# A shared expert's up weights loaded one stage earlier, and six row scatters issued one stage later

**Profile.** How to read it: one execution, slowest core, us unless ns; L and a number is a source line. 1 busy time by engine, 2 the same in 40 slices (tenths; PEclk the granted TensorE clock), 3 DMA queues, 4 the chain that set the end, 5 groups by cost and what they waited for, 6 DMA issues and landing times. The chain is left out here.

```text
span 3005.4 us, 64776 instructions
## 1 busy us (share of the span) xinstructions
PE 2605.2 (87%) x19820; PEld 2191.9 (73%) x19821; DVE 1955.8 (65%) x6103; ACT 1548.9 (52%) x4636; POOL 916.9 (31%) x820
## 2 busy tenths in 40 slices
PE   6984986699996699999967589999999989799996
PEld 5762554566664599999955489999999988467774
DVE  5667323688785688878872467777777788445554
ACT  5885221699995555555562344444444544223332
POOL 2110786201101422222216511111111145536664
PEclk9996755799998799999989799999999999899998
DMA  6003456899501111111114533233323244756776
GB/s 195 2 2 126 88 94 127 286 361 340 178 2 45 63 36 54 36 46 35 36 71 142 180 97 102 85 103 102 102 85 101 82 131 135 323 110 115 117 117 156
DMA packets 241444, 346.39 MB, mean 115 GB/s; under 512 B 30592, under 2 KB 208312, under 8 KB 238112
## 3 DMA queue, kind: packets, MB, share of 16 engines
q1 hardware_dynamic: 202208, 282.08, 29.0%
q0 software_dynamic: 38976, 61.11, 11.0%
HBM read 108.56 MB, written 150.64 MB: 86 GB/s over the span
## 5 line engine op out<-in xcount | busy, mean ns | idle before, releaser
L666 PE MATMUL bank<-norm_t_high,w 128*128 128x256 f32 (+1 forms) x2176 | 444.9, 286 | 8.3 <-DVE w L865 8.3
L830 ACT ACTIVATE probs<-bank,neg_max 128x256 f32<-128x256 f32 (+1 forms) x512 | 224.9, 444 | 404.3 <-DVE inv L946 395.6
L1269 ACT ACTIVATE probs<-neg_scores,bound 128x256 f32<-128x256 f32 (+1 forms) x768 | 366.8, 485 | 3.7 <-DVE bound L1340 3.3
L666 PEld LDWEIGHTS bank<-norm_t_high,w 128*128 128x128 f32 x2176 | 361.7, 193 | 9.1 <-issue 9.1
L666 PE MATMUL bank<-norm_t_low,w 128*128 128x256 f32 (+1 forms) x1088 | 309.2, 284 | 0.0
L1340 DVE CUSTOM_DVE_ANT_0 neg_scores<-bank,table 128x256 f32<-128x256 f32 (+1 forms) x768 | 261.7, 397 | 63.4 <-PE bank L1181 63.4
L981 POOL TENSOR_TENSOR summed<-turned 128x512 f32<-128x512 f32 x64 | 82.5, 1289 | 612.7 <-DVE turned L897 603.0
L3017 POOL DMA_INDIRECT sums<-norm_ffn x127 | 197.4, 1554 | 156.5 <-ACT norm_ffn L2914 141.1
L726 PE MATMUL bank<-k,q 128*128 128x256 f32 (+1 forms) x1536 | 244.3, 295 | 0.0
L952 DVE SCALAR_TENSOR_TENSOR x_sb<-bank,inv,x_sb 128x256 f32<-128x256 f32 (+1 forms) x512 | 224.3, 480 | 28.9 <-DVE inv L946 18.7
L838 ACT ACTIVATE probs_t<-bank 128x384 fp32r<-128x384 f32 (+1 forms) x256 | 139.7, 546 | 198.9 <-PE bank L736 198.7
(11 more groups left out here) (439 smaller groups left out, 6040.5 us busy)
## 6 DMA issues: line engine op xcount, KB each, us to landing
rows<-blank SPq DMA_DIRECT2D x1, 77976.0 KB, 241.2
z<-norm_t_high SPq DMA_DIRECT2D x96, 256.0 KB, 2.5
z<-norm_t_low SPq DMA_DIRECT2D x96, 256.0 KB, 2.5
norm_ffn<-rows SPq DMA_DIRECT2D x127, 152.0 KB, 2.6
weights<-in_experts SPq DMA_DIRECT2D x1, 17024.0 KB, 49.2
q_turned<-halves SPq DMA_DIRECT2D x256, 64.0 KB, 2.0
k_turned<-halves SPq DMA_DIRECT2D x256, 64.0 KB, 2.0
rows<-in_attention SPq DMA_DIRECT2D x7, 1280.0 KB, 6.5
```

The lines of the kernel that those rows point to most:

```text
L666: ins = nc.tensor.matmul(out, stationary(a), moving(c), start=(kt == 0 and m == 0), stop=(kt == n - 1 and m == 2))
L830: ins = nc.scalar.activation(probs[j % 2][:, t, 0:width], s_bank[j % 2][:, score_columns(causal, t)], ACT.Exp, bias=neg_max[j % 2][:, t:t ...
L1269: ins = nc.scalar.activation(probs[q % 2][g][:, t, 0:width], neg_scores[g][:, t, 0:width], ACT.Exp, bias=bound[q % 2][:, g, t:t + 1], scal ...
```

**Starting point.**

- median of 3 runs: 3003.29 us (3003.15 to 3003.52)
- the profiled execution: 3007.2 us
- its span: 3005.4 us
- mean granted clock of TensorE: 0.92 of full speed
- PE busy: 2605.2 us (87%)
- DVE busy: 1955.8 us (65%)
- ACT busy: 1548.9 us (52%)
- POOL busy: 916.9 us (31%)

**Task.**

```python
def _L3_ffn_ref(hidden_states, gate_w, w_gate, w_up, w_down, sw_gate, sw_up, sw_down):
    ...
    x = hidden_states.reshape(-1, H)
    scores = jax.nn.sigmoid(x @ gate_w)
    ...
    _, selected_experts = jax.lax.top_k(masked_scores, K)
    weights = jnp.take_along_axis(original_scores, selected_experts, axis=-1)
    weights = weights / jnp.sum(weights, axis=-1, keepdims=True)
    ...
    g = jax.lax.ragged_dot(xs, w_gate, group_sizes)
    u = jax.lax.ragged_dot(xs, w_up, group_sizes)
    d = jax.lax.ragged_dot(jax.nn.silu(g) * u, w_down, group_sizes)
    out = d[unsort_idx].reshape(T, K, H)
    expert_out = jnp.sum(out * weights[..., None], axis=1)
    shared = jax.nn.silu(x @ sw_gate) * (x @ sw_up) @ sw_down
    return (expert_out + shared).reshape(B, S, H)
```

**Patch.** The shared expert's weights are split. The up part (768 KB) gets a buffer that lives from the attention on and is loaded in the normalisation stage ahead of the last attention; the down part (384 KB) is loaded in `routed_stage`, behind the small tables and ahead of the experts' weights. GpSimd leaves out the scatters of the attention's last two slots (six scatters, all of batch 5) and issues them at the beginning of `routed_stage`. The first five tiles of rows are loaded as soon as their places are known and the last chunk's first block is being reached, ahead of the last load of experts' weights, and TensorE's wait for those weights moves from the first transpose to the first expert's up matmul.

```diff
@@ norm_stage of the last attention
-                   + ([(staged_last, w_in[G - 1], last_w_loaded)] + dispatch.early_loads if dispatch else []), measured=measured, normed=normed)
+                   + ([(staged_last, w_in[G - 1], last_w_loaded)] + dispatch.early_loads + dispatch.late_loads if dispatch else []), measured=measured, normed=normed)
@@ GpSimd in the attention
                 over_slots(pool, piece, none, none, none, none, begin=late_begin,
-                           end=lambda s: dispatch.pool_end(pool, s))
+                           end=lambda s: dispatch.pool_end(pool, s) if s < dispatch.SLOTS * B - dispatch.HELD else None)
@@ class Dispatch
+    HELD = 2
...
+        self.shared = sb("shared_up", [P, cfg.shared_ups])
...
+        self.late_loads = [(self.shared[:], shared_in[:, 0:cfg.shared_ups], self.shared_loaded)]
@@ routed_stage
+    EARLY_ROWS = (TILES * P - 512) // ROW
...
-        shared = st.sb("shared", [P, shared_width])
+        downs = st.sb("shared_down", [P, cfg.shared_downs])
...
-                sp.dma_start(shared[:], shared_in).then_inc(shared_loaded, 16)
                 for target, source in TABLES:
                     sp.dma_start(target[:], source).then_inc(tables_loaded, 16)
+                sp.dma_start(downs[:], shared_in[:, cfg.shared_ups:]).then_inc(downs_loaded, 16)
                 load_weights(0, rows_at)
                 for n in (2, 3):
                     sp.wait_ge(dispatch.sent[n], all_sent(n))
                     load_weights(batch_rows(Dispatch.SENT[n - 1]), batch_rows(Dispatch.SENT[n]))
...
                 sp.wait_ge(s_y_done, 2 * (CHUNKS - 1))
                 load_weights(rows_at, rows_at + SB * CHUNK)
+                sp.wait_ge(expert_ready, 1)
+                sp.wait_ge(s_up_done, (CHUNKS - 1) * SB)
+                for e in range(EARLY_ROWS):
+                    load_rows(e)
                 sp.wait_ge(s_y_done, 2 * CHUNKS)
                 load_weights(rows_at + SB * CHUNK, batch_rows(Dispatch.SENT[1]))
-                sp.wait_ge(expert_ready, 1)
-                for e in range(NT):
+                for e in range(EARLY_ROWS, NT):
                     if e >= RING:
                         sp.wait_ge(added[(e - RING) % SUMS], landed(e - RING))
-                    at = sp.value_load(place_at[0:1, e:e + 1], min_val=0, max_val=E * cfg.room)
-                    sp.dma_start(tile_rows[e % RING], scratch.rows[bass.ds(at, P), :]).then_inc(row_loaded[e % RING], 16)
+                    load_rows(e)
...
                 def transpose_rows(e):
-                    if e == 0:
-                        pe.wait_ge(expert_ready, 1)
-                        pe.wait_ge(zeroed, 1)
-                        pe.wait_ge(weights_loaded, 16 * WEIGHT_LOADS)
...
                 def up(e):
+                    if e == 0:
+                        pe.wait_ge(expert_ready, 1)
+                        pe.wait_ge(zeroed, 1)
+                        pe.wait_ge(weights_loaded, 16 * WEIGHT_LOADS)
...
             def _(pool):
-                for s in range(FIRST, LAST + 4):
-                    dispatch.pool_begin(pool, s)
+                for s in range(FIRST - Dispatch.HELD, LAST + 4):
+                    if s >= FIRST:
+                        dispatch.pool_begin(pool, s)
                     dispatch.pool_end(pool, s)
```

More of the change, by code:

```diff
@@ L2360, in __init__ @@
         self.id_at, self.gates_at = self.row - 1, C
-        self.room = TILES * P
+        self.room, self.shared_ups, self.shared_downs = TILES * P, -(-shared // P) * 2 * KT * P, -(-shared // P) * C
         assert self.row == BLANK
@@ L2402, with __init__ @@
     SENT = (4, 6, 7, 8)
-    def __init__(self, core, cfg, scratch, stack, rows_stack, router_in, earlier_in, base_in, token_in):
+    HELD = 2
+    def __init__(self, core, cfg, scratch, stack, rows_stack, router_in, earlier_in, base_in, token_in, shared_in):
         nc = core.nc
@@ L2444, in __init__ @@
         self.count = 0
+        self.shared_loaded = sem("shared_loaded")
         self.early_loads = [(self.router_w[:], router_in, self.loaded), (self.base[:], base_in, self.loaded),
                             (self.token[:], token_in, self.loaded), (self.earlier[:], earlier_in, self.loaded)]
+        self.late_loads = [(self.shared[:], shared_in[:, 0:cfg.shared_ups], self.shared_loaded)]
     def batch_at(self, s, step):
@@ L2679, in routed_stage @@
     PER_CHUNK = B // CHUNKS
-    shared_down_at = SB * 2 * KT * P
-    shared_width = shared_down_at + SB * C
     s_gate_bank, s_up_bank = bank[2:4], (bank[0], bank[5])
@@ L2731, in routed_stage @@
         assert free.at <= KT * TILES * P
-        again = Arena(shared, 0)
+        again = Arena(dispatch.shared, 0)
         x_t = [again.take(P, [KT, P]) for _ in range(2)]
+        hidden = [again.take(P, [KL * P]) for _ in range(2)]
         acted = [again.take(P, [H]) for _ in range(2)]
-        hidden = [again.take(P, [KL * P]) for _ in range(2)]
+        assert again.at <= cfg.shared_ups
+        again = Arena(downs, 0)
         hidden_t = [again.take(P, [KL, P]) for _ in range(2)]
-        assert again.at <= shared_width
+        assert again.at <= cfg.shared_downs
         room = Arena(weights, rows_at)
@@ L2746, in routed_stage @@
         over, tiles_of, past = st.sb("over", [E, TILES]), st.sb("tiles_of", [E, 1]), st.sb("past", [E, 1])
-        iota, expert_of = st.sb("iota", [P, E]), st.sb("expert_of", [P, NT])
-        place = st.sb("place", [1, NT])
-        expert_at, place_at = st.sb("expert_at", [1, NT], I32), st.sb("place_at", [1, NT], I32)
+        iota, expert_of, place = st.sb("iota", [P, E]), st.sb("expert_of", [P, NT])[:], st.sb("place", [1, NT])[:]
+        expert_at, place_at = st.sb("expert_at", [1, NT], I32)[:], st.sb("place_at", [1, NT], I32)[:]
         picked = st.sb("picked", [P, E])
         gate = st.sb("gate", [P, RING])
-        shared_loaded, tables_loaded, weights_loaded = st.sem("shared_loaded"), st.sem("tables_loaded"), st.sem("weights_loaded")
+        tables_loaded, weights_loaded, downs_loaded = st.sem("tables_loaded"), st.sem("weights_loaded"), st.sem("downs_loaded")
         chain, ready, counts_done, tiles_ready, past_done = st.sem("chain"), st.sem("ready"), st.sem("counts_done"), st.sem("tiles_ready"), st.sem("past_done")
@@ L2782, in _, with load_rows @@
                     load_weights(batch_rows(Dispatch.SENT[n - 1]), batch_rows(Dispatch.SENT[n]))
+                def load_rows(e):
+                    at = sp.value_load(place_at[0:1, e:e + 1], min_val=0, max_val=E * cfg.room)
+                    sp.dma_start(tile_rows[e % RING], scratch.rows[bass.ds(at, P), :]).then_inc(row_loaded[e % RING], 16)
                 sp.wait_ge(s_y_done, 2 * (CHUNKS - 1))
                 load_weights(rows_at, rows_at + SB * CHUNK)
+                sp.wait_ge(expert_ready, 1)
+                sp.wait_ge(s_up_done, (CHUNKS - 1) * SB)
+                for e in range(EARLY_ROWS):
+                    load_rows(e)
                 sp.wait_ge(s_y_done, 2 * CHUNKS)
                 load_weights(rows_at + SB * CHUNK, batch_rows(Dispatch.SENT[1]))
-                sp.wait_ge(expert_ready, 1)
-                for e in range(NT):
+                for e in range(EARLY_ROWS, NT):
                     if e >= RING:
                         sp.wait_ge(added[(e - RING) % SUMS], landed(e - RING))
-                    at = sp.value_load(place_at[0:1, e:e + 1], min_val=0, max_val=E * cfg.room)
-                    sp.dma_start(tile_rows[e % RING], scratch.rows[bass.ds(at, P), :]).then_inc(row_loaded[e % RING], 16)
+                    load_rows(e)
                 sp.wait_ge(y_done, NT)
@@ L2823, in shared_up @@
                     if m == 0:
-                        pe.wait_ge(shared_loaded, 16)
+                        pe.wait_ge(dispatch.shared_loaded, 16)
                     if k == 0:
@@ L2831, in shared_up @@
                             at = ((k * 2 + u) * KT + kt) * P
-                            ins = nc.tensor.matmul(to[m % 2][:], shared[:, at:at + P], dispatch.norm_kt[:, kt, tokens],
+                            ins = nc.tensor.matmul(to[m % 2][:], dispatch.shared[:, at:at + P], dispatch.norm_kt[:, kt, tokens],
                                                    start=(kt == 0), stop=(kt == KT - 1))
@@ L2837, in shared_down @@
                     pe.wait_ge(s_hidden_ready, (c + 1) * SB)
+                    if c == 0:
+                        pe.wait_ge(downs_loaded, 16)
                     for j in range(TC // 2):
@@ L2841, in shared_down @@
                             for k in range(SB):
-                                at = shared_down_at + k * C
+                                at = k * C
                                 ins = nc.tensor.matmul(y_bank[j][:, (t % 2) * C:(t % 2 + 1) * C], s_hidden[c % 2][:, k, t * P:(t + 1) * P],
-                                                       shared[:, at:at + C], start=(k == 0), stop=(k == SB - 1))
```

(14 more changed lines are left out.)

**Predicted.** The last stage's matmuls were taken to wait for two transfers, the shared weights and the scatters, then to run as a chain. +13 (wait) -1.5 (rows) -0.5 (attention's end) gave +11 us: 3013 us, range 3000 to 3021 us.

**Outcome.** About level: a run takes 0.42% more time than it did.

The changed kernel takes 3017.13 us (median of 10 executions, 3009.16 to 3021.07), the kernel before 3003.22 us in the same sessions (2999.93 to 3006.33): the ratio is 1.0042, with a 95% interval of 1.0031 to 1.0054. The change makes the kernel 13.9 us slower.

A forecast was written before the change was run, and what follows sets the result against it.

The forecast's parts named there:

- The wait for the twelfth scatter: Last stage, before the product overwriting part of the rows area: twelfth scatter lands at 2619, 13 us later than before.
- What sets the scatters' pace: Scatter queue beside the 17 MB load: 144 packets in 21 us, but 823 in 12 us once it was over.
- the forecast's way to the other side: Last stage: more queued scatters share bandwidth better, twelfth lands no later than sixth did; 2996 us; chance of faster 0.15.
- The 5.6 us saved on the shared weights: Last stage's start: idle for the shared expert's weights removed, 5.6 us, then lost in the wait for the scatters.
- The early tiles of rows: Before the first expert matmul: tiles arrive early, so transpose and copy leave the path, 1.5 us saved.
- The end of the attention: End of the attention, ahead of the last stage: may gain some tenths, entered in the sum as -0.5 us.

**Why the prediction was right.**

The main cause: the change issues six row scatters, until now sent during the attention, at the beginning of the next stage, where they queue beside the 17 MB load of experts' weights. Twelve scatters instead of six must land before the shared expert's second chunk may overwrite their rows. The twelfth lands 32.5 us after its issue, TensorE stands idle for 21.2 us, and the kernel takes 3017.13 us instead of 3003.22 us. With the scatters put back into the attention, and nothing else undone, it took 2996.63 us; with nothing but the scatters moved, 3016.92 us; the kernel before took 3001.03 us beside these two.

The forecast was 3013 us, in a range of 3000 to 3021 us. Its sum of +11 us, on the 3003.3 us of before, is 3014.3 us.

**The wait for the twelfth scatter** was forecast at 13 us more. Counted from the barrier, the product that waits starts at 48.2 us instead of 33.3 us: +14.9 us. The mechanism held, but the number rests in part on luck. The forecast divided the 32.6 us in which the kernel before issued and landed six scatters of batch 5 by six, 5.4 us each. But GpSimd issued none between the third and the fourth of them, because a step in the statistics of batch 7, for which it waits for VectorE, comes first (the kernel before, 2562 to 2590 us):

```profile
2576.34 0.96 POOL L2519 DMA_INDIRECT rows<-rows,slot  x1 [0.30 <-issue]
...
2588.72 0.72 POOL L2501 TENSOR_TENSOR rstd<-var_eps,minus_half 128x2 f32<-128x2 f32 x1
...
2589.64 1.04 POOL L2519 DMA_INDIRECT rows<-rows,slot  x1 [0.20 <-issue]
```

The third landed at 2588.2 us, the last three at 2598.2, 2602.3 and 2606.4 us, and from 2588 to 2592 us no packet of a scatter ran. The pace under the load is therefore 4.1 us for a scatter, before and after the change. At 5.4 us each the forecast came to a landing 33 us later, and cut this to 13 us by its own judgement, because the pace would rise when the load ends and the first scatters would meet an empty queue. The second reason was right: the first two landed before the load began to weigh. The first was not: the load ended 5.5 us after the twelfth scatter had landed, and in the forecast's own numbers too it ended (2624.7 us) after that landing (2619 us). Two scatters that land at once and ten at 4.1 us come to within 2 us of the measured landing.

**What sets the scatters' pace** was only described in the forecast (slow beside the load, fast behind it). The runs show it. While both queues had work, they moved the same number of packets, 233 and 233 in 20 us, and a packet of the load was 34 KB. When the load was cut into 16 loads, its packets were 7.7 KB, the two queues together still moved 421 GB/s instead of 436, and the scatter queue moved 36 packets in a us instead of 11.7; TensorE's wait was gone and the kernel took 2987.46 us. If the load had starved the scatters by bytes, the size of its packets would have changed nothing. This is also why the forecast's way to the other side fell, by which more scatters in the queue would take a larger share: each queue had one packet in two with twelve scatters to land and with six (231 and 232 in 20 us with the scatters back in the attention). The Trainium skill states this taking of turns, in "DMA: Bandwidth & Descriptors", section "Queues, rings and completion order": each DMA engine takes turns between the queues that have work, and changes only at the end of a packet. The traces agree, with 233 packets of each queue.

**The 5.6 us saved on the shared weights** were forecast to be lost in the same wait. In the changed kernel most of the gain is lost, since TensorE waits 21.2 us a little later, but not all: with the scatters moved and the weights loaded as before, the product started 51.2 us after the barrier, 3.0 us later than here. So the reason given, that the scatters' landing is a fixed point, is not generally true. With the scatters back in the attention and the weights still loaded early, the first expert comes after 79.1 us instead of 85.7 us. Of these 6.6 us the early tiles give 1.1 us, so that about 5.5 us are kept. In this kernel, as in the one before, GpSimd issues the last scatter of batch 5 behind the statistics of batch 7, which VectorE computes behind its product on the first chunk: with TensorE 5.6 us earlier, that issue moves from 19.1 us after the barrier (2592.27 less 2573.20) to 12.6 us (2584.62 less 2571.98), and the landing moves with it.

**The early tiles of rows** were forecast at 1.5 us. From the end of the last shared product to the first expert's matmul it takes 5.9 us instead of 7.0 us (2656.4 to 2662.3, and 2651.9 to 2658.9): 1.1 us. The last load of the experts' weights, 4.97 us, is what ends last there now.

**The end of the attention** was the term that was sized wrong: forecast 0.5 us, measured 4.2 us, VectorE's idle time at the barrier of 5.18 us down to 1.00 us. It came back as 5.16 us when the scatters were put back, so scatters issued up to the attention's end lengthen the barrier. They don't do so by being in flight: the last one was issued at 2565.82 us and landed after 2.5 us, and no packet of any queue ran between that and the barrier's end at 2573.20 us. In both kernels with such scatters that end came 7.4 us after the last issue. What GpSimd does in this time the traces don't show.

The sum over the profiled executions is +14.9 - 1.1 = +13.8 us in the stage, -4.2 us for the barrier, +3.1 us for the attention (839.3 us instead of 836.2 us from its start to its last VectorE instruction) and -0.3 us behind the first expert: +12.4 us. Most of the 3.1 us isn't an effect of the early load: with that load in place three other kernels took 837.0 to 837.9 us, and the one with the scatters moved alone took 836.9 us. I take them for the difference between single executions, whose times for the changed kernel as a whole are 12 us apart, but no run shows it. So the boundary that the forecast was about gave +9.6 us in the trace where it said +11, and 4.3 us of the 13.9 us timed stay unexplained by it. In the four other kernels the timed difference is 0.9 to 2.4 us above what the trace gives at this boundary. That the forecast lies within 4 us of the time measured is in part luck: the wait was sized too short, the barrier's gain too small, and the rest wasn't forecast.

Moving the load instead of the scatters was tried too. With the 17 MB load issued only when the twelve scatters had landed, each scatter took 2.5 us and the wait was gone, but the last scatters then ran under the load and the loads behind them came late: 2999.44 us, with two waits of 9.4 and 6.7 us at the stage's end.

**What to carry to other kernels.**

When a small transfer gates the work, look at what else is queued beside it, and count the packets of both queues: if the numbers are equal while both have work, the packet size of the big transfer sets the pace of the small one. Cutting the big load into pieces of about 1 MB, 8.3 KB for each partition, cost 3% of the combined rate here and gave the gating scatters three times their pace; that was worth more than either order of the transfers that was tried. And before work is moved over a barrier to shorten the barrier, read what it will stand beside on the other side: moved alone, the six scatters gained 4.2 us at the barrier, and the first expert came 103.3 us behind it instead of 85.7 us. And when a pace is read from a trace as time by count, look first whether the queue was ever empty in that time: here this turned 4.1 us for a scatter into 5.4 us.

**What the hardware showed that I had not expected.**

- Two queues with work share the DMA engines packet by packet: 233 to 233 packets in 20 us in the changed kernel, 226 to 226 in the kernel with nothing but the scatters moved, although a packet of the load carries 34 KB and one of a scatter 3.3 KB on average (0.78 MB / 233).
- A barrier right behind GpSimd's scatters is longer: VectorE was idle for 5.18 and 5.16 us in the two kernels that issue scatters up to the end of the attention, and for 1.00 us in all four that don't. The last scatter had landed 4.9 us before the longer barrier ended.
- Sixteen loads of 1 MB kept the DMA engines almost as busy as one of 17 MB: 421 GB/s against 436 GB/s, scatters included.
